# Delta rule with the two halves of the sequence side by side

## The edit

The 256 tokens of a sequence become two halves of 128 tokens (`g` = 0, 1) that run side by side. There are three runs (`z`): the first half of the tokens from the state zero; the second half from zero; and the second half once more without values, from the unit matrix, which gives the share of the state at token 128 in each later output. In each of the 128 steps DVE does its four stages twice: on run 0 (8 keys x 16 sequences = 128 elements) and on runs 1 and 2 together (256 elements). `S` no longer gets `w x v` from POOL: the value of the next token enters as a ninth summand, -v, in the sum over keys, so that the sum `E` is output minus the next value, and wb x E is the whole change of S. So `toward`, `WV` and the products of value and beta go; the sum over keys runs over 9 rows of `prod`, of which ACT fills the ninth ahead, half a slot at a time. `prod` now has a place for each of the 8 tokens of a slot. POOL adds the value back once per slot (`keep_outputs`), and ACT copies the third run over the used keys (`keep_unit_run`). A slot is 8 steps, which makes 16 slots as before, and the spread keys of a slot are as many numbers as before. The sequences of one half lie 64 bytes apart in `RW`, 32 bytes in `E` and in `prod`; the sum over keys reads rows of 9 elements, 512 bytes apart; `S` and `away` are packed.

`do` gets a part in front: DVE makes a mask and, for four sequences at a time, a 128 x 128 matrix from the state at the end of run 0; PE transposes it, ACT evicts it, PE multiplies it with the third run, DVE adds that to the outputs of the second half, and only then POOL multiplies these four sequences by the gate.

```diff
     HD = P // HEADS
-    SLOT = 16
-    HALF = BATCH // 2
-    SLOTS = SEQ // SLOT
+    SLOT = 8
+    HALF = SEQ // 2
+    SLOTS = HALF // SLOT
...
+        S = ph.sb("S", [P, 3, HD, BATCH])
...
-                    nc.vector.tensor_tensor(vT[:], vT[:], betaT[:], ALU.mult).then_inc(chain, 1)
...
-            RW = ps.sb("RW", [P, 2, HD, 2, BATCH, SLOT])
-            WV = sh.XN[:].rearrange("p t c -> p (t c)").rearrange("p (i k b t) -> p i k b t", i=2, k=HD, b=BATCH)
-            O = ps.sb("O", [P, 2, BATCH, SLOT])
-            S, toward = ps.sb("S", [P, HD, BATCH]), ps.sb("toward", [P, HD, BATCH])
-            away, prod = ps.sb("away", [P, HD, BATCH]), ps.sb("prod", [P, HD, BATCH])
+            RW = ps.sb("RW", [P, 2, HD, 2, BATCH, 2, SLOT])
+            prod = sh.XN[:].rearrange("p t c -> p (t c)")[:, 0:3 * (HD + 1) * BATCH * SLOT].rearrange(
+                "p (z k b t) -> p z k b t", z=3, k=HD + 1, b=BATCH)
+            E = ps.sb("E", [P, 2, 3, BATCH, SLOT])
+            away = ps.sb("away", [P, 3, HD, BATCH])
...
-            PARTS = (slice(0, HALF), slice(HALF, BATCH))
-            PIECES = 2 * HD + 1
...
+            v_next = vT[:, 1:TOK + 1].rearrange("p (b g t) -> p b g t", b=BATCH, g=2)
...
+            RUNS = (slice(0, 1), slice(1, 3))
...
                         act.wait_ge(o_ok, 2 + 2 * SLOT * (c + 1))
-                        nc.scalar.activation(out[:, :, bass.ds(c * SLOT, SLOT)], O[:, half], ACT.Copy).then_inc(out_ok, 1)
+                        nc.scalar.activation(r[:, :, 0, bass.ds(c * SLOT, SLOT)], E[:, half, 2], ACT.Copy).then_inc(z_ok, 1)
...
+                        for q in range(2):
+                            if not isinstance(c, int) or c > 0:
+                                act.wait_ge(o_ok, 2 + 2 * SLOT * (c - 1) + SLOT * q + SLOT)
+                            at = slice(q * SLOT // 2, (q + 1) * SLOT // 2)
+                            nc.scalar.activation(
+                                prod[:, 0:2, HD, :, at],
+                                v_next[:, :, :, bass.ds(c * SLOT + q * SLOT // 2, SLOT // 2)].rearrange("p b g t -> p g b t"),
+                                ACT.Copy, scale=-1.0).then_inc(fill_ok, 1)
...
-                        k, part = q // 2, PARTS[q % 2]
-                        nc.gpsimd.tensor_tensor(WV[:, half, k, part, 1:SLOT], RW[:, half, k, 0, part, 0:SLOT - 1],
-                                                v[:, part, bass.ds(c * SLOT + 1, SLOT - 1)], ALU.mult).then_inc(wv_ok, 1)
...
-                            for i, part in enumerate(PARTS):
-                                pool.wait_ge(s_ok, 2 * t + i + 1)
-                                nc.gpsimd.tensor_tensor(toward[:, :, part], S[:, :, part], WV[:, half, :, part, j],
-                                                        ALU.add).then_inc(toward_ok, 1)
...
+                    def keep_outputs(c, half):
+
+                        pool.wait_ge(o_ok, 2 + 2 * SLOT * (c + 1))
+                        nc.gpsimd.tensor_tensor(out_halves[:, :, :, bass.ds(c * SLOT, SLOT)],
+                                                E[:, half, 0:2].rearrange("p g b t -> p b g t"),
+                                                v_next[:, :, :, bass.ds(c * SLOT, SLOT)], ALU.add).then_inc(out_ok, 1)
...
-                        before = O[:, half, :, j - 1] if j else O[:, 1 - half, :, SLOT - 1]
+                        before = E[:, half, :, :, j - 1] if j else E[:, 1 - half, :, :, SLOT - 1]
                         for stage in range(4):
-                            for i, part in enumerate(PARTS):
+                            for i, run in enumerate(RUNS):
                                 count = 2 * t + i + 1
+                                wide = [P, i + 1, HD, BATCH]
                                 if stage == 0:
                                     dve.wait_ge(o_ok, count)
-                                    nc.vector.tensor_tensor(away[:, :, part], RW[:, half, :, 1, part, j],
-                                                            before[:, part].unsqueeze(1).broadcast_to(wide),
+                                    nc.vector.tensor_tensor(away[:, run], RW[:, half, :, 1, :, i, j].unsqueeze(1).broadcast_to(wide),
+                                                            before[:, run].unsqueeze(2).broadcast_to(wide),
                                                             ALU.mult).then_inc(away_ok, 1)
                                 elif stage == 1:
                                     dve.wait_ge(away_ok, count)
-                                    dve.wait_ge(toward_ok, count)
-                                    nc.vector.tensor_tensor(S[:, :, part], toward[:, :, part], away[:, :, part],
-                                                            ALU.subtract).then_inc(s_ok, 1)
+                                    nc.vector.tensor_tensor(S[:, run], S[:, run], away[:, run], ALU.subtract).then_inc(s_ok, 1)
                                 elif stage == 2:
                                     dve.wait_ge(s_ok, count + 2)
-                                    nc.vector.tensor_tensor(prod[:, :, part], RW[:, half, :, 0, part, j], S[:, :, part],
-                                                            ALU.mult).then_inc(prod_ok, 1)
+                                    nc.vector.tensor_tensor(prod[:, run, 0:HD, :, j],
+                                                            RW[:, half, :, 0, :, i, j].unsqueeze(1).broadcast_to(wide),
+                                                            S[:, run], ALU.mult).then_inc(prod_ok, 1)
                                 else:
                                     dve.wait_ge(prod_ok, count)
-                                    nc.vector.tensor_reduce(O[:, half, part, j], prod[:, :, part].rearrange("p k b -> p b k"),
+                                    if j % (SLOT // 2) == 0 and i == 0:
+                                        dve.wait_ge(fill_ok, 2 * c + 2 * j // SLOT + 1)
+                                    nc.vector.tensor_reduce(E[:, half, run, :, j],
+                                                            prod[:, run, :, :, j].rearrange("p z k b -> p z b k"),
                                                             AX.X, ALU.add).then_inc(o_ok, 1)
 
...
-                    for k in range(HD):
-                        ins = nc.vector.tensor_tensor(WV[:, 0, k, :, 1:SLOT], RW[:, 0, k, 0, :, 0:SLOT - 1], v[:, :, 1:SLOT],
-                                                      ALU.mult)
...
+                    nc.vector.tensor_reduce(unit[:], sh.ident[:].rearrange("p (h k) -> p k h", k=HD), AX.X, ALU.add
+                                            ).then_inc(unit_ok, 1)
...
+                    nc.vector.memset(S[:, 0:2], 0.0).then_inc(s_ok, 1)
+                    dve.wait_ge(unit_ok, 1)
+                    nc.vector.tensor_copy(S[:, 2], unit[:].unsqueeze(2).broadcast_to([P, HD, BATCH])).then_inc(s_ok, 1)
...
+                    nc.vector.tensor_scalar(E[:, 1, 1, :, SLOT - 1:SLOT], v_next[:, :, 0, HALF - 1:HALF], -1.0, None, ALU.mult
+                                            ).then_inc(o_ok, 1)
+                    nc.vector.tensor_copy(E[:, 1, 2, :, SLOT - 1:SLOT], r[:, :, 0, HALF - 1:HALF]).then_inc(o_ok, 1)
+                    dve.wait_ge(s_ok, 2)
...
                             reached(dve, out_ok, c - 1)
+                            reached(dve, z_ok, c - 1)
                             for j in range(SLOT):
                                 step(c, half, j)
...
+                        pool.wait_ge(whole, c // 2 + 1)
...
+                    def turn(q):
+                        pe.wait_ge(squared, q + 1)
+                        reached(pe, kept, q - 1)
+                        for i in range(FOUR):
+                            ins = nc.tensor.transpose(ps_turn[:, q % 2, i * P:(i + 1) * P], square[:, q % 2, i, :], sh.ident[:])
...
+                    def more(q):
+                        pe.wait_ge(kept, q + 1)
+                        reached(pe, whole, q - 1)
+                        for i in range(FOUR):
+                            ins = nc.tensor.matmul(ps_more[:, q % 2, i * P:(i + 1) * P], turned[:, q % 2, i, :],
+                                                   unit_run[:, FOUR * q + i, 0, :], start=True, stop=True)
...
+                        nc.scalar.activation(turned[:, q % 2].rearrange("p i c -> p (i c)"), ps_turn[:, q % 2, :], ACT.Copy
+                                             ).then_inc(kept, 1)
...
+                    nc.vector.tensor_reduce(mask[:], spread[:].rearrange("p k c -> p c k"), AX.X, ALU.add).then_inc(masked, 1)
...
+                            nc.vector.tensor_tensor(
+                                square[:, q % 2].rearrange("p i (h k) -> p i h k", k=HD),
+                                mask[:].rearrange("p (h k) -> p h k", k=HD).unsqueeze(1).broadcast_to(wide),
+                                S[:, 0, :, FOUR * q:FOUR * q + FOUR].rearrange("p k b -> p b k").unsqueeze(2).broadcast_to(wide),
```

(6 more changed lines are left out.)

93 lines of the change are left out of this document (47 added, 46 removed).

## What the kernel has to compute

```python
def _L1_attn_b_ref(x, Wv, Wo, Wg, Wb):
    # H = 16 heads, dd = 8
    rk = x.reshape(Bb, Tt, H, dd)
    rk = rk / jnp.maximum(jnp.linalg.norm(rk, axis=-1, keepdims=True), 1e-12)
    wk = jnp.pad(rk[:, :-1], ((0, 0), (1, 0), (0, 0), (0, 0)))
    v = (x @ Wv.T).reshape(Bb, Tt, H, dd)
    gate = jax.nn.sigmoid(x @ Wg.T)
    beta = jax.nn.sigmoid(x @ Wb.T)
    def step(S, inp):
        rk_t, wk_t, v_t, g_t, b_t = inp
        pred = jnp.einsum('bhk,bhkd->bhd', wk_t, S)
        err = (v_t - pred) * b_t[..., None]
        S = S + wk_t[..., None] * err[..., None, :]
        o = jnp.einsum('bhk,bhkd->bhd', rk_t, S) * g_t[..., None]
        return (S, o)
    ...
    _, out = lax.scan(step, S0, xs)
    out = jnp.moveaxis(out, 0, 1).reshape(Bb, Tt, Dd)
    return out @ Wo.T
```

## The kernel as it stood

| | |
|---|---|
| median of 3 runs (lowest, highest) | 4161.46 us (4160.51, 4163.69) |
| the profiled execution: its time, its span | 4163.31 us, 4161.6 us |
| delta rule, `ds` (from the first DMA issue) | 3446.5 to 3500.0 us |
| delta rule, `dr` until the first token | 3500.8 to 3514.2 us |
| delta rule, the 256 tokens | 3514.2 to 3948.6 us |
| delta rule, `do` until the last addition to x | 3948.6 to 3961.6 us |
| busy in the whole span: PE, DVE, ACT, POOL | 76%, 63%, 44%, 39% |

### One profiled run, no edit

One profiled execution on the slowest core, in us unless ns is written; L12 is line 12 of the kernel. 1 busy time (PEld: TensorE's weight loads), 2 busy tenths in 40 slices (PEclk: granted clock), 3 DMA queues, 4 the chain that ended last, 5 costly groups with the idle time before them and its releaser, 6 DMA issues. The chain is left out here.

```text
span 4161.6 us, 86593 instructions
## 1 busy us (share of the span) xinstructions
PE 3148.1 (76%) x22928; PEld 2488.1 (60%) x22928; DVE 2622.7 (63%) x8135; ACT 1835.0 (44%) x5245; POOL 1629.5 (39%) x2887
## 2 busy tenths in 40 slices
PE   6999999999994548999996457888885765333177
PEld 5888888888883536777775343555554553222155
DVE  5666666666663365666664252777774456999954
...
DMA packets 159509, 110.79 MB, mean 27 GB/s; under 512 B 24625, under 2 KB 148801, under 8 KB 159105
## 3 DMA queue, kind: packets, MB, share of 16 engines
...
...
## 5 line engine op out<-in xcount | busy, mean ns | idle before, releaser
L351 POOL TENSOR_TENSOR aa_prob<-aa_prob,aa_inv 128x128 f32<-128x128 f32 (+1 forms) x512 | 248.6, 506 | 918.5 <-DVE aa_inv L567 918.5
L663 POOL TENSOR_TENSOR ab_prob<-ab_prob,ab_inv 128x128 f32<-128x128 f32 (+1 forms) x512 | 248.2, 506 | 334.4 <-DVE ab_inv L819 327.5
L374 PE MATMUL aa_proj<-aa_xs,aa_w 128*128 128x256 f32 x1280 | 362.5, 398 | 13.0 <-DMA aa_w<-in_L_attn_a_W_qkv 11.7
L787 ACT ACTIVATE ab_prob<-ab_ps_score,ab_low 128x128 f32<-128x128 f32 (+1 forms) x512 | 211.5, 424 | 303.6 <-PE ab_ps_turn L721 301.6
L482 ACT ACTIVATE aa_qkv<-aa_proj 128x512 f32<-128x512 f32 x384 | 229.3, 597 | 258.6 <-PE aa_proj L374 197.9
L2262 PE MATMUL dr_bank<-da_rT,da_spread 128*128 (+1 forms) x256 | 96.8, 467 | 242.2 <-ACT dr_RW L2280 234.4
L1792 POOL TENSOR_TENSOR lm_sq<-lm_comp 128x512 f32<-128x512 f32 x128 | 161.2, 1259 | 271.9 <-DVE lm_comp L1958 259.4
L2312 POOL TENSOR_TENSOR dr_toward<-dr_S,XN 128x64 f32<-128x64 f32 x512 | 179.8, 370 | 216.7 <-DVE dr_S L2341 151.6
L374 PEld LDWEIGHTS aa_proj<-aa_xs,aa_w 128*128 128x128 f32 x1280 | 214.1, 191 | 45.2 <-issue 13.2
L540 DVE SCALAR_TENSOR_TENSOR aa_look<-aa_th_look,aa_ahead 128x384 f32<-128x384 f32 x256 | 183.1, 715 | 88.7 <-ACT aa_th_look L488 88.7
L813 DVE TENSOR_REDUCE ab_low<-ab_ps_score 128x1 f32<-128x128 f32 (+1 forms) x512 | 147.5, 351 | 141.2 <-PE ab_ps_score L714 141.2
...
## 6 DMA issues: line engine op xcount, KB each, us to landing
...
lm_feat<-la_qk SPq DMA_DIRECT2D x256, 8.0 KB
...
```

The costliest lines, as they stand in the source:

```text
L351: ins = nc.gpsimd.tensor_tensor(prob[:, h, a:b], prob[:, h, a:b], inv[:, h, t:t + 1].broadcast_to([P, b - a]), ALU.mult)
L374: ins = nc.tensor.matmul(proj[:, i * SEQ:(i + 1) * SEQ], w[:, m, :], xs[:, k, :], start=True, stop=True)
L663: ins = nc.gpsimd.tensor_tensor(prob[:, h, a:b], prob[:, h, a:b], inv[:, h, t:t + 1].broadcast_to([P, b - a]), ALU.mult)
L787: nc.scalar.activation(prob[:, h, a:b], ps_score[:, h, a:b], ACT.Exp, bias=low[:, h, t:t + 1], accum_out=total[:, h, t:t + 1]).then_inc(ex ...
```

## Measured

Faster: a run takes 0.85% less time than it did.

| | before | after |
|---|---|---|
| median of 4 runs each (lowest, highest) | 4162.34 us (4160.51, 4163.69) | 4124.26 us (4123.06, 4129.49) |
| the profiled execution: its span | 4161.6 us | 4121.3 us |
| first statistics of the keys (`ds_n`) to the first step | 64.1 us | 55.7 us |
| the 256 tokens, or the 128 steps | 434.4 us | 393.9 us |
| from there to the last addition to x | 13.0 us | 25.8 us |

The ratio is 0.9915, 95% interval 0.9902 to 0.9927: 35 us faster (0.9%), where 27 us less, 4135, was forecast. From `ds_n` on, the layer takes 475.4 us where it took 511.4, -36.0. The other 4 us of the spans' difference are not the change's: `ds_n` starts at 3446.7 us for 3450.1, behind layers whose instructions are the same, and what follows the last addition is 0.8 us shorter.

A forecast was written before the change was run, and what follows sets the result against it. DVE, busy 412.5 of 434.4 us, was taken to bound the token stage. Stage 389 + 10 + 5 + 1 = 405 us, so -29; ahead -7, behind +9: -27, giving 4135 us on the median; range 4095 to 4178.

The forecast's parts named there:

- The price of a strided instruction: DVE's 128 steps: 67 ns plus 1.042 ns an element, strided rows extra; 3.04 us a step, 389 us.
- all but four of a row pay one element: DVE's strided instructions: 12.5 ns for a row of 16, 5.2 for a row of 9; fitted to three points.
- rival 4: DVE's steps: the stride price, about 38 ns, belongs to the instruction, not its elements; stage 325 us, total 4054; chance 0.06.
- rival 1: DVE's steps: every strided element pays, written or read; stage 446 us, total 4175, slower; chance 0.15.
- rival 3: DVE's steps: price stays half an element at rows of 16; step 2.81 us, total 4105; chance 0.15.
- The strided write of `prod`: DVE's 128 steps: 0.2 ns an element over 384 elements a step, 10 us; bounds 0 and 51.
- POOL, 5 us: POOL's 16 instructions of 256 elements in the stage cost DVE 5 us; bounds 0 and 12.
- The jumps, 1 us: Six jumps of DVE's loop, now 202 instructions: no stall, 1 us in all; bounds 0 and 18.
- Ahead, -7: Ahead of the stage: values-and-beta product goes, -4.4 us, and DVE's eight first-slot products, -2.6; new setup fits into DVE's wait.
- Behind, +9: Last phase: gate multiplications wait for `whole`, 7.2 us to the first, later groups up to 2.4 more; +9, bounds 7 and 13.

The follow-up runs named there:

- the fold: Kernel before with only the ninth summand and POOL's addition per slot; 256 tokens in order, no halves, slots of 16: 4085.57 us, ratio 0.9816.
- the folds with slots of 8: The fold with slots of 8: 4079.16 us; then sequences innermost in `RW`, `E` and `prod`: 4035.1 us; then keys innermost in `prod`: 4025.27 us.

## Review

### Why the prediction was right, and where it was not

- **The price of a strided instruction** carried the sum, and as a sum it held: a step 3.04 us forecast, 3.043 measured. `away` 300 and 534 ns, measured 301 and 541; `S` 200 and 334, measured 202 and 335; the sum 300 and 534, measured 313 and 566, 45 more; `prod` 300 and 534, measured 282 and 503, 49 less. That the two misses cancel is luck. The rule behind it, "all but four of a row pay one element", fell. The step that failed is taking `away` and `prod` for one case: over the packed 202 and 335 one strided operand costs 76 and 155 ns, 0.6 of an element each, two cost 99 and 206, some 0.75. The rule's 12 of 16 elements met `away`, with its two operands. All prices grow with the count, so rival 4 is out; rival 1 would have wanted 133 and 267 everywhere, and rival 3, half an element, is nearly what one strided operand costs, but not two.
- **The strided write of `prod`** was entered with 10 us on top. With packed reads it would have been more, 15 + 127 ns a step, 18 us; behind the strided read it is 4 + 13 ns, 2 us, and inside the 49 ns above. The addition of the two prices failed.
- **POOL, 5 us:** 4 measured, 393.9 less 389.5, and with the addition away 3.3 of them go. One reading behind it was partial: in the earlier trace rows the second `prod` starts the sum after 0.26 us and not 0.17 (0.43 for the pair, less the 0.17 of the first), while POOL makes `toward`; so that token was not free of POOL. In the fold, which has no `toward`, it is 0.17.
- **The jumps, 1 us:** no gap over 0.04 us stands at any of the six. The body of before is longer than the 390 counted: its trace holds 454 rows of DVE between two jumps, 64 of them a wait for `toward` that stands by itself (L2340). So bodies of 394, 403 and 454 stall for 2.4 to 3.1 us, and bodies of 202 for nothing in the changed kernel, 0.30 us with the keys innermost and 0.36 to 0.46 in the folds with slots of 8, whose turns are the shortest. The Trainium skill (Runtime: NRT & Kernel Launch, Instruction fetch mechanics) gives a window of two pages, 512 instructions in all, and has a jump out of it stall. A body of 202 nearly without stalls fits that, but the other three are below 512 as well. How much of the window lies behind the jump no run here shows.
- **Ahead, -7:** -8.3 from `ds_n` to the first step: 4.7 up to the first instruction of `dr`, where the product of values and beta was (4.4 forecast), 2.4 behind the eighth eviction, where the eight products were (2.6 forecast), and 1.3 between, which was not forecast.
- **Behind, +9:** +12.8, within the bounds of 7 and 13. The way to the first gate was right but for 1.0 us: 1.7 us until the phase's first instruction starts (1.2 assumed), and 7.7 for the 7.2 of work. What was missing is the rest, 4.7 us where 1.8 was allowed: two gates last 2.0 us beside DVE's squares (1.4 together), POOL stands for 1.3 before the third, and from the last gate to the last addition it is 3.7 us for 1.9, since the first projection stands behind all products in PE's list. The term had no place for a change of the granted clock, by which the same instructions take 24.6 to 28.8 us; 25.8 was one draw of it.
- **The sum:** -40.5 - 8.3 + 12.8 = -36.0 against -29 - 7 + 9 = -27. Of the 11 us by which the stage beats its forecast 10 are the term for the write.

What the prediction did not weigh is whether the halves are what gains. They are not. Two tokens of the fold alone take 2 x 1.32 = 2.64 us, a step of the halves 3.04: halving the count of instructions saves eight times 67 ns, 0.54 us, and the 528 elements more, at 1.04 ns, cost 0.55. The strides make the loss: over the packed line they cost some 0.85 us a step, and 0.46 in two tokens of the fold. From the kernel before, the fold took POOL's work off DVE's path (mean token 1.70, then 1.44). Most of that was the pieces of `WV`: in the kernel before, the median token takes 1.38 to 1.40 us at the first five places of a slot, which have no piece, 1.5 to 1.8 at the next ten and 2.09 at the last; in the last slot, for which POOL has no piece left to make, its median is 1.38. The fold's takes 1.32. The halves gave some of the gain back: the mean step of the changed kernel is 3.08 us, two mean tokens of the fold 2.88. With the keys innermost in `prod` the two are even, 308.5 and 309.7 us: a step takes 2.31 and two tokens 2.24, but the fold has 32 slots to turn where the halves have 16. The fold alone still has the shorter tail. A packed fold with slots of 16 was not run.
